# LSTM with residual: x projected per step in the recurrence's column tiles, weights loaded in 32-row pieces

## The diff under test

The projection of a step is done in the same form as its recurrence: 48 matmuls with 32-column stationaries of the transposed x, onto the same PSUM bank, one step ahead of the recurrence. The seed of a bank is now the bias, scaled by ACT. The items, their PSUM banks, the staging tile and the relayout DMAs are gone. x is cast, split and transposed for four steps at a time, and the residual is added for four steps at a time. A weight block is loaded by four DMAs of 32 rows each where it was one DMA of 128 rows; the bias tile has a quarter of its size; x of the second to fourth chunk is loaded after all weights. The loop over 8 steps runs 63 times and not 62.

```diff
-    w_v = [w.rearrange("(j k e) g -> k j e g", j=J, k=J)[k] for w in (w_x, w_h) for k in range(J)]
+    w_v = [[w[j * P + k * N:j * P + (k + 1) * N, :] for j in range(J)] for w in (w_x, w_h) for k in range(J)]
...
-        bias_raw = sb("bias_raw", [P, J, G], F32)
-        bias_sc = sb("bias_sc", [P, J, G], F32)
+        bias_raw = sb("bias_raw", [P, G], F32)
+        zeros = sb("zeros", [P, G], F16)
-        x_parts = sb("x_parts", [P, 2, P], F16)
-        xT = sb("xT", [P, 2, 2, J, N, GROUP], F16)
-        xw_stage = sb("xw_stage", [P, 2, G], F32)
-        xw = sb("xw", [P, 2, GROUP, G], F32)
+        x_hi = sb("x_hi", [P, GROUP * P], F16)
+        x_lo = sb("x_lo", [P, GROUP * P], F16)
+        xT = sb("xT", [P, 2, 2, GROUP, P], F16)
-        h_full = sb("h_full", [P, P], F32)
+        h_full = sb("h_full", [P, GROUP, P], F32)
...
+            def load_w(n):
+                for j in (0, 2, 1, 3):
+                    sp.dma_start(w_raw[j * N:(j + 1) * N, n, :], w_v[n][j]).then_inc(w_loaded[n], 16)
...
+            load_x(0, 0)
             for n in range(J):
-                sp.dma_start(w_raw[:, n, :], w_v[n]).then_inc(w_loaded[n], 16)
+                load_w(n)
             for j in range(J):
                 src = bias.rearrange("(o g f) -> o g f", o=1, g=GATES)[:, :, j * P:(j + 1) * P]
-                sp.dma_start(bias_raw[:, j, :].rearrange("p (g f) -> p g f", g=GATES),
-                             src.broadcast_to([P, GATES, P])).then_inc(bias_loaded, 16)
+                sp.dma_start(bias_raw[j * N:(j + 1) * N, :].rearrange("p (g f) -> p g f", g=GATES),
+                             src.broadcast_to([N, GATES, P])).then_inc(bias_loaded, 16)
             for n in range(J, 2 * J):
-                sp.dma_start(w_raw[:, n, :], w_v[n]).then_inc(w_loaded[n], 16)
-            sp.wait_ge(x_loaded, X_DMA)
...
+                load_w(n)
+            for c in range(1, SLOTS):
+                sp.wait_ge(x_loaded, c * X_DMA)
+                load_x(c, c * CHUNK)
...
-            def recur(parity, k, stationary, w, last=False):
-                for j in range(J):
-                    mm = nc.tensor.matmul(gates[parity][j * N:(j + 1) * N, :], stationary[:, k * N:(k + 1) * N],
-                                          w[:, 1, k, j, :], start=False, stop=last, skip_group_check=True)
+            def add(bank, stationary, w, which, k):
+                for j in range(J):
+                    mm = nc.tensor.matmul(gates[bank][j * N:(j + 1) * N, :], stationary, w[:, which, k, j, :],
+                                          start=False, stop=False, skip_group_check=True)
                 return mm
-            def project(m8):
-                j, group = m8 % GROUP, m8 // GROUP
...
+            def project(t, s, waits=False):
+                slot, r = (s // GROUP) % 2, s % GROUP
+                for part, w in ((0, w_hi), (0, w_lo), (1, w_hi)):
+                    for k in range(J):
+                        if waits and w is w_hi and not part:
+                            pe.wait_ge(w_hi_ready, k + 1)
+                        if waits and w is w_lo:
+                            pe.wait_ge(w_lo_ready, k + 1)
+                        add(s % 2, xT[:, slot, part, r, k * N:(k + 1) * N], w, 0, k)
+            def recur(t, s):
                 now = t + 1 if isinstance(t, int) else pe.snap(t + 1)
-                pe.wait_ge(seeded, now)
                 pe.wait_ge(hT_hi_ready, now)
-                for k in range(J):
-                    recur(s % 2, k, hT_hi, w_hi)
-                for k in range(J):
-                    recur(s % 2, k, hT_hi, w_lo)
+                for w in (w_hi, w_lo):
+                    for k in range(J):
+                        add(s % 2, hT_hi[:, k * N:(k + 1) * N], w, 1, k)
                 pe.wait_ge(hT_lo_ready, now)
                 for k in range(J):
-                    mm = recur(s % 2, k, hT_lo, w_hi, last=(k == J - 1))
+                    mm = add(s % 2, hT_lo[:, k * N:(k + 1) * N], w_hi, 1, k)
                 mm.then_inc(gates_ready, 1)
-                if left >= ITEM_AHEAD:
-                    m8 = (s + ITEM_AHEAD) % BODY
...
+            def step(c, s, left):
+                t = c * CHUNK + s
+                recur(t, s)
+                if left:
+                    if (s + 1) % GROUP == 0:
+                        pe.wait_ge(xT_ready, t + (1 + GROUP))
+                    pe.wait_ge(seeded, t + 2)
+                    project(t + 1, (s + 1) % CHUNK)
+            pe.wait_ge(zeros_ready, 1)
             for p in range(2):
-                mm = nc.tensor.matmul(gates[p][:, :], w_hi[:, 0, 0, 0, 0:P], w_hi[:, 0, 0, 0, :],
-                                      start=True, stop=True)
+                mm = nc.tensor.matmul(gates[p][:, :], zeros[:, 0:P], zeros[:, :], start=True, stop=True)
             mm.then_inc(banks_open, 1)
-            pe.wait_ge(w_lo_ready, J)
-            for m in range(ITEM_AHEAD):
...
+            pe.wait_ge(seeded, 1)
+            pe.wait_ge(xT_ready, GROUP)
+            project(0, 0, waits=True)
+            for k in range(J):
+                pe.wait_ge(w_lo_ready, J + k + 1)
             steps(mybir.EngineType.PE, step)
...
             def seed(t, s):
-                if s % GROUP == 0:
-                    for p in range(2):
...
+                nc.scalar.activation(gates[s % 2][:, :], bias_raw[:, :], ACT.Copy, scale=WSCALE).then_inc(seeded, 1)
+            def cast_x(group):
+                nc.scalar.activation(x_hi[:, :], x_ring[:, ring_of(group)], ACT.Copy).then_inc(x_hi_ready, GROUP)
+            def step(c, s, left):
+                t = c * CHUNK + s
                 act.wait_ge(gates_ready, t + 1)
                 bank = gates[s % 2]
                 nc.scalar.activation(i_f[:, :], bank[:, 0:2 * P], ACT.Sigmoid,
...
                 nc.scalar.activation(tanh_c[:, :], c_state[:, :], ACT.Tanh).then_inc(tanh_c_ready, 1)
                 if left >= 2:
                     act.wait_ge(o_ready, t + 1)
-                    seed(t + 2, (s + 2) % BODY)
+                    seed(t + 2, s + 2)
+                if s % GROUP == 0 and left >= GROUP:
+                    if (s + GROUP) % CHUNK == 0:
+                        act.wait_ge(x_loaded, (t + (GROUP + CHUNK)) * (X_DMA // CHUNK))
+                    cast_x(c * 2 + (s // GROUP + 1))
...
+            act.wait_ge(x_loaded, X_DMA)
+            cast_x(0)
             for n in range(J):
                 split_hi(n)
             act.wait_ge(bias_loaded, 16 * J)
-            nc.scalar.activation(bias_sc[:, :, :], bias_raw[:, :, :], ACT.Copy, scale=WSCALE).then_inc(bias_ready, 1)
-            for n in range(J, 2 * J):
-                split_hi(n)
             act.wait_ge(banks_open, 1)
             seed(0, 0)
             seed(1, 1)
+            for n in range(J, 2 * J):
+                split_hi(n)
             steps(mybir.EngineType.Activation, step)
...
+            def split_x(group):
+                dve.wait_ge(x_hi_ready, group * GROUP + GROUP)
+                nc.vector.tensor_tensor(x_lo[:, :], x_ring[:, ring_of(group)], x_hi[:, :],
+                                        ALU.subtract).then_inc(x_lo_ready, GROUP)
+            def transpose_x(part, slot):
+                src = (x_hi, x_lo)[part]
+                return nc.vector.transpose(xT[:, slot, part, :, :].rearrange("p r m -> p (r m)"), src[:, :])
...
-                if left >= ITEM_AHEAD:
-                    stage(t + ITEM_AHEAD, (s + ITEM_AHEAD) % BODY)
...
+                r, slot = s % GROUP, (s // GROUP + 1) % 2
+                if left >= GROUP - r:
+                    if r == 0:
+                        split_x(group + 1)
+                    if r == 1:
+                        transpose_x(0, slot)
+                    if r == 2:
+                        dve.wait_ge(x_lo_ready, t + (GROUP + GROUP - r))
+                        transpose_x(1, slot).then_inc(xT_ready, GROUP)
+                if r == GROUP - 1:
+                    ring = x_ring[:, ring_of(group)]
+                    nc.vector.tensor_tensor(ring, ring, h_full[:, :, :].rearrange("p r f -> p (r f)"),
+                                            ALU.add).then_inc(out_ready, GROUP)
...
+            nc.vector.memset(zeros[:, :], 0.0).then_inc(zeros_ready, 1)
             nc.vector.memset(c_state[:, :], 0.0).then_inc(c_zeroed, 1)
...
             transpose_h(h_lo_ready, h_lo, hT_lo, hT_lo_ready, 1)
-            dve.wait_ge(x_loaded, X_DMA)
-            for t in range(2 * GROUP):
...
+            split_x(0)
+            transpose_x(0, 0)
+            dve.wait_ge(x_lo_ready, GROUP)
+            transpose_x(1, 0).then_inc(xT_ready, GROUP)
+            for n in range(2 * J):
+                split_lo(n)
             dve.wait_ge(c_zeroed, 1)
             steps(mybir.EngineType.DVE, step)
```

More of the change, by code:

```diff
@@ L37 @@
 WSCALE = 64.0
-BODY = 8
+CHUNK = 8
+GROUP = 4
 SLOTS = 4
-ITEM_AHEAD = 6
-XT_AHEAD = 10
 def lstm_residual(nc, x, h0, w_x, w_h, bias, out):
@@ L49, in lstm_residual @@
     G = GATES * P
```

(158 more changed lines are left out.)

## What the kernel has to compute

```python
xW = jnp.einsum('ntd,dk->tnk', x, Wx) + b

def step(carry, xw_t):
    prev_h, prev_c = carry
    a = xw_t + prev_h @ Wh
    i = sigmoid(a[:, :H]); f = sigmoid(a[:, H:2 * H])
    o = sigmoid(a[:, 2 * H:3 * H]); g = tanh(a[:, 3 * H:])
    next_c = f * prev_c + i * g
    next_h = o * tanh(next_c)
    return (next_h, next_c), next_h

_, hs = lax.scan(step, (h0, c0), xW)
return x + transpose(hs, (1, 0, 2))
```

## The kernel as it stood

| what | value |
| --- | --- |
| median time of three runs | 2893.3 us (2890.71 to 2894.53) |
| span of the profiled execution | 2897.8 us |
| PE busy | 2782.1 us (96%) |
| PE weight load busy | 1174.7 us (41%) |
| DVE busy | 2098.0 us (72%) |
| ACT busy | 813.2 us (28%) |
| share of PE in the chain that ended last | 95%: recurrence 48%, projection 47% |
| moved by DMA | 211.12 MB, of it 43.06 MB read from and 33.55 MB written to HBM |

### Its profile

One profiled execution on the slowest core, in us unless ns is written; L12 is line 12 of the kernel. 1 busy time (PEld: TensorE's weight loads), 2 busy tenths in 40 slices (PEclk: granted clock), 3 DMA queues, 4 the chain that ended last, 5 costly groups with the idle time before them and its releaser, 6 DMA issues.

```text
span 2897.8 us, 78417 instructions
## 1 busy us (share of the span) xinstructions
PE 2782.1 (96%) x30722; PEld 1174.7 (41%) x30722; DVE 2098.0 (72%) x6689; ACT 813.2 (28%) x2594; POOL 0.2 (0%) x4
## 2 busy tenths in 40 slices
PE   1599999999999999999999999999999999999997
PEld 0244444444444444444444444444444444444443
DVE  2477777777777777777777777777777777777774
ACT  1222222222222222222222222222222222222222
POOL 0000000000000000000000000000000000000000
PEclk9799999999999999999999999999999999999998
DMA  3333333333333433433333333333334333333331
GB/s 99 90 69 69 75 72 72 76 72 70 76 72 69 79 69 69 79 69 73 76 71 73 73 72 76 72 69 76 72 69 80 69 71 77 69 74 75 72 64 44
DMA packets 216309, 211.12 MB, mean 73 GB/s; under 512 B 16484, under 2 KB 149732, under 8 KB 215268
## 3 DMA queue, kind: packets, MB, share of 16 engines
q1 hardware_dynamic: 216160, 210.83, 36.1%
q10 hardware_dynamic: 132, 0.07, 0.0%
HBM read 43.06 MB, written 33.55 MB: 26 GB/s over the span
## 4 chain that ended last, share of the span: by engine, by line
PE 95%; SPq 3%; DMA 0%; DVE 0%; issue 0%; ACT 0%; DVEq 0%
PE gates L222 48%; PE xw_ps L232 47%; SPq L197 1%; SPq L158 1%; DMA xw<-xw_stage 0%; SPq L200 0%; SPq L194 0%; ACT i_f L289 0%; ACT tanh_c L296 0%; DVE c_state L358 0%; DVE f_c L354 0%; DVE hT_hi L349 0%; DVE h_hi L361 0%; DVE xw_stage L344 0%; DVE i_g L356 0%
## 5 line engine op out<-in xcount | busy, mean ns | idle before, releaser
L232 PE MATMUL xw_ps<-w_hi,xT 128*128 128x512 f16 x4096 | 1061.1, 382 | 66.7 <-DVE w_lo L385 34.2
L289 ACT ACTIVATE i_f<-gates 128x256 f32<-128x256 f32 x512 | 196.6, 384 | 1615.7 <-PE gates L222 1615.7
L232 PEld LDWEIGHTS xw_ps<-w_hi,xT 128*128 128x128 f16 x4096 | 360.3, 98 | 650.6 <-issue 194.6
L222 PE MATMUL gates<-w_hi,hT_hi 128*32 128x512 f16 x8192 | 538.8, 383 | 14.1 <-DVE hT_hi L349 12.2
L222 PE MATMUL gates<-w_lo,hT_hi 128*32 128x512 f16 x8192 | 535.3, 381 | 0.0
L222 PE MATMUL gates<-w_hi,hT_lo 128*32 128x512 f16 x8192 | 532.5, 380 | 1.2 <-issue 1.2
L232 PE MATMUL xw_ps<-w_lo,xT 128*128 128x512 f16 x2048 | 528.2, 380 | 0.0
L354 DVE TENSOR_TENSOR f_c<-i_f,c_state 128x128 f32<-128x128 f32 x512 | 150.5, 294 | 416.4 <-ACT i_f L289 416.4
L336 DVE STREAM_TRANSPOSE xT<-x_parts 128x256 f16<-128x256 f16 x512 | 394.0, 770 | 17.4
L344 DVE TENSOR_TENSOR xw_stage<-xw_ps,bias_sc 128x512 f32<-128x512 f32 x512 | 333.7, 652 | 27.2 <-DMA xw<-xw_stage 21.8
L283 ACT ACTIVATE gates<-xw 128x512 f32<-128x512 f32 x512 | 300.4, 587 | 93.6 <-DMA xw<-xw_stage 93.6
(11 more groups left out here) (19 smaller groups left out, 865.7 us busy)
## 6 DMA issues: line engine op xcount, KB each, us to landing
xw<-xw_stage SPq DMA_DIRECT2D x512, 256.0 KB, 3.9
x_ring<-in_x_dram SPq DMA_DIRECT2D x256, 128.0 KB, 3.7
out_dram<-x_ring SPq DMA_DIRECT2D x256, 128.0 KB, 2.8
w_raw<-in_L_cond_Wx_dram SPq DMA_DIRECT2D x4, 1024.0 KB
w_raw<-in_L_cond_Wh_dram SPq DMA_DIRECT2D x4, 1024.0 KB
bias_raw<-in_L_cond_b_dram SPq DMA_DIRECT2D x4, 256.0 KB, 21.7
h_raw<-in_cond_dram ACTq DMA_DIRECT2D x1, 64.0 KB
```

The costliest lines, as they stand in the source:

```text
L222: mm = nc.tensor.matmul(gates[parity][j * N:(j + 1) * N, :], stationary[:, k * N:(k + 1) * N], w[:, 1, k, j, :], start=False, stop=last, s ...
L232: mm = nc.tensor.matmul(xw_ps[m8 % 2][:, :], xT[:, group, part, k, :, :].rearrange("f n r -> f (n r)"), w[:, 0, k, j, :], start=(n == 0), ...
L289: nc.scalar.activation(i_f[:, :], bank[:, 0:2 * P], ACT.Sigmoid, scale=UNSCALE).then_inc(if_ready, 1)
```

## Measured

The kernel now needs 6.5% less time.

| | before | after |
| --- | --- | --- |
| median time | 2893.9 us (2890.7 to 2895.9) | 2707.5 us (2704.6 to 2708.8) |
| span of the profiled execution | 2897.8 us | 2706.5 us |
| first recurrence starts | 119.89 us | 48.75 us |
| one step in the loop | 5.40 us | 5.18 us |
| PE busy | 2782.1 us (96%) | 2657.2 us (98%) |

The ratio of the times is 0.9353 (95% interval 0.934 to 0.9366): 186 us faster. The start gained less than forecast, and the step, forecast to stay, became shorter.

The account below looks back on a forecast made before the run. TensorE was taken to set the pace, with an unchanged step of 5.40 us. From 2893.3 us, 84 us saved at the start and 2 us added at the end gave 2811 us, range 2790 to 2842.

Parts of the forecast that it names:

- The step was said to stay at 5.40 us: Steady loop on TensorE: 48 column-tile matmuls replace twelve full ones, again 2.70 us, so the step does not change.
- The start was said to lose 84 us: Weight loads before the first recurrence: pieces spread over all DMA engines, moving it from 119.89 to near 36 us.
- the time of a block: Loading 1 MB of weights at the start: 11.9 us falls to a quarter, 3 us; eight land by about 27 us.
- The end was said to cost 2 us: Last steps: five more carry a projection and so are 0.33 us longer each, 2 us back.
- The way to end slower: Projection in the loop: four times the instructions stretch 511 steps by 0.2 us, 102 us, near 2913 us; slower 0.08.
- the gate chain is hidden: Steady loop: the chain ends with hT_hi at 1005.16, 0.33 us before TensorE could use it.

## Afterwards

### Why the prediction was wrong

The prediction was 2811 us with a range of 2790 to 2842 us; the measured 2707.5 us lie outside it. The direction was right, and the reason given for it was the smaller part.

**The step was said to stay at 5.40 us. This is the step that failed.** The argument was that four column tiles cost as much as one full matmul, since 16 column tiles and 4 full matmuls (a group of either) are both listed with about 1.04 us, and that each half of the step, the recurrence and the projection, takes 2.70 us and would take 2.70 us again. The equality holds: a group of either shape takes 0.86 to 0.88 us in the kernel before, from its start to the next. But three such groups are 2.6 us, not 2.70 us. The missing 0.1 us is a gap at each change between the two shapes, where the distance is 0.96 us, and a change that leaves one shape removes both gaps of a step. This is the main cause of the outcome: 507 steps at 5.402 us became steps of 5.183 us, 111 us of the 191 us between the two profiled spans.

Three runs show it. With the projection alone recast into column tiles, and every transfer, staging operation and wait of the old kernel kept, the time fell from 2894.1 to 2803.0 us. With one 128x128 matmul put into the column tiles of each projection of the new kernel, at a place without a wait or a change of PSUM bank, the time rose from 2707.5 to 2820.2 us, 0.110 us for each of two switches a step. The rest of the gap, 0.04 us a step, went when the wait for the seed was moved in the recast old kernel from the start of the recurrence, where it stood beside the wait for the transposed state, to the start of the projection: 2803.0 became 2786.4 us.

The Trainium skill states a mechanism in the page "TensorEngine Tiling (Array Packing)", section "Key Properties": changing the tiling mode, not just the tile, drains TensorE. The trace fits this, as far as it can show it: in the kernel before the first weight load of a new shape starts together with its matmul, after 0.42 us without a weight load, while within a half step a load starts 0.21 us ahead of its matmul. That nothing is left in TensorE by then isn't shown, since the ends of matmuls are modelled. The page gives no price; the measured one is 0.11 us. The late load alone does not cost it: in the recast old kernel a load starts together with its matmul too, ahead of a projection at 1004.74 us, and the distance there is the usual 0.87 us (1003.87 to 1004.74). The weight loads of the kernel before, and that one of the recast kernel:

```profile
1004.32 0.74 PEld L232 LDWEIGHTS xw_ps<-w_hi,xT 128*128 128x128 f16 x4
...
1005.49 0.55 PEld L222 LDWEIGHTS gates<-w_hi,hT_hi 128*32 128x32 f16 x16 [0.42 <-issue]
```

```profile
1004.74 0.55 PEld L233 LDWEIGHTS xw_ps<-w_hi,xT 128*32 128x32 f16 x16 [0.31 <-DVE xT L339]
```

**The start was said to lose 84 us and lost 71 us.** The reason was right: whole blocks keep only a quarter of the DMA engines busy, and pieces of 32 rows spread over all 16. The Trainium skill, page "DMA: Bandwidth & Descriptors", section "Rules for kernel authors", says that an outermost dimension of size c below 16 confines a transfer to at most c engines; the outermost dimension of the old view was 4, and the measured share of 0.25 agrees. The mis-sized term is the time of a block, taken as a quarter of 11.9 us, 3 us. It is 4.6 us, 13 us more for eight blocks, since 16 engines move 235 GB/s, 14.7 GB/s each, where four (by the share of 0.25) moved 99 GB/s, 25 GB/s each. With whole blocks loaded again the new kernel took 2756.9 us, 49.4 us more. The other 22 us of the start, which the prediction put into one sum with the pieces, are no effect of the pieces: with whole blocks in both kernels the last weight split starts 15 us earlier in the new one, whose queue has a quarter of the bias among the weights and other x and relayout transfers beside them, and the first recurrence follows it after 5.2 us and not 12.6 us.

**The end was said to cost 2 us and gave 9 us.** The old kernel had no projection left to fill its last steps. The prediction took such a step as 0.33 us shorter than a full one. Only the first of five was shorter, 5.23 us; the other four took 6.90 us, because after the first idle time of 2.45 us the granted clock of TensorE fell to 0.50 (1.2 GHz) for a part of each step, with 2.44 us idle in each of them. In the new kernel all steps but the last carry a projection, and its last groups start 0.86 us apart.

**The way to end slower did not happen.** Four times as many projection instructions were to stretch it by 0.2 us a step. The groups of the projection in column tiles start 0.86 us apart, as those of the recurrence do.

**That the gate chain is hidden was right, but its slack was smaller and is now used up.** The gate chain is the work of ACT and DVE from the finished gates to the transposed state that the next recurrence needs. The prediction saw a slack of 0.33 us. The old kernel's first step without a projection, still at the full clock, took 5.23 us and not 5.40 us: recurrence and gate chain alone need that long, and the slack was 0.17 us. In the recast old kernel such a step takes 5.22 us (2761.09 to 2766.31 us), as long as its full steps, so there the gate chain set the pace; moving the wait for the seed shortened just this path. In the new kernel the transposed state is ready at 1003.01 + 0.31 = 1003.32 us, its first weight load, which waits for it, starts at 1003.38 and its first matmul at 1003.44 us, 0.87 us after the start of the group before it (1002.57 us). TensorE and the gate chain now both need about 5.18 us.

Two things stay open: why a DMA engine is slower in the loads by pieces, which differ from whole blocks in the number of engines (16 and not 4) and also in the partitions that one DMA writes (32 and not 128), and why a second wait beside the first costs 0.04 us a step. The seed it waits for is written some 5 us ahead, so it is not a late release; with it the first weight load starts 0.12 us after the transposed state, without it 0.06 us.

### What to carry to other kernels

When one engine seems to be busy all the time, take the distance between the starts of equal groups of instructions, inside a stage and across its borders: here 0.87 us inside and 0.96 us at the border, twice a step, was most of the 111 us that the steps lost, and neither the busy share nor the durations showed it. Keep small and full matmuls in the same tile shape when they alternate in a loop, since column tiles cost nothing by themselves here and a change of shape costs 0.11 us; and look at the busy share of the DMA engines under a load: here 32 entries in the outermost dimension in place of 4 raised it from 0.25 to 1.03. Before further work on TensorE in this kernel, the gate chain has to become shorter, because both now need about 5.18 us a step.

### What the runs showed of the hardware that was not expected

- A switch between 128x128 and 128x32 matmuls costs 0.110 us, with no wait nearby; the distance is 0.32 us in place of 0.22 us in either direction.
- Four column tiles of 512 moving columns take 0.216 us (0.863 / 4), as one full matmul does, for whole loops of 48 + 48 matmuls a step.
- Moving one of two semaphore waits away from a border that TensorE reaches just in time gives 16.6 us, 0.03 us a step, though what the wait is for was done some 5 us earlier.
- Loads of the same 8 KB rows move 235 GB/s with all 16 DMA engines busy (share 1.03), 2.4 times the 99 GB/s at a share of 0.25.
- Removing 134 MB of on-chip relayout traffic (512 moves of 256 KB) gave at most 0.01 us a step: the kernel that keeps it, with one tile shape and the early wait, has 5.19 us against 5.18 us.
